# Negated maxima of the attention scores carried by three extra contraction rows, in place of selector matmuls

**Profile.** The page is one execution under the profiler, slowest core; times in us unless marked ns, Lnnn a source line. Parts: engine busy times, 40 slices in busy tenths (PEclk is TensorE's granted clock), DMA queues, the critical chain, the costliest instruction groups (busy, mean ns, idle before and its releaser), DMA issues.

```text
span 669.9 us, 10839 instructions
## 1 busy us (share of the span) xinstructions
PE 604.9 (90%) x4120; PEld 461.2 (69%) x4120; DVE 394.1 (59%) x752; ACT 292.3 (44%) x589; POOL 201.1 (30%) x186
## 2 busy tenths in 40 slices
PE   7668979789969799887999998999999999999995
PEld 3347756448537585664798887888778786789862
DVE  2566547652686526646301486666867878778623
ACT  0105323353113541246324466666666555647620
POOL 1005565262012611131100004344544333445411
PEclk9789989899979999999999997999999999999999
DMA  7695262002952248960008001000000000000000
GB/s 260 151 256 149 62 173 64 2 1 62 166 119 60 85 86 159 229 126 0 1 1 186 3 1 63 1 1 1 1 1 1 0 1 32 1 1 1 2 0 31
DMA packets 45426, 42.59 MB, mean 64 GB/s; under 512 B 21632, under 2 KB 33408, under 8 KB 45376
## 3 DMA queue, kind: packets, MB, share of 16 engines
q1 hardware_dynamic: 45376, 41.91, 25.8%
HBM read 35.73 MB, written 6.16 MB: 63 GB/s over the span
## 4 chain that ended last, share of the span: by engine, by line
PE 70%; DVE 15%; ACT 7%; issue 4%; DMA 1%; POOL 1%; SPq 0%; POOLq 0%; ACTq 0%; DVEq 0%
PE psum L1377 14%; PE psum L1660 6%; PE psum L1627 4%; PE psum L1383 4%; PE psum L1385 4%; PE psum L1384 4%; PE psum L1397 4%; PE psum L1451 3%; PE psum L1645 3%; PE psum L1646 2%; PE psum L1616 2%; PE psum L1647 2%; PE psum L1617 2%; DVE nmax L941 2%; PE psum L1618 2%
## 5 line engine op out<-in xcount | busy, mean ns | idle before, releaser
L800 POOL TENSOR_TENSOR att<-att,xrden 128x768 f32<-128x768 f32 x64 | 94.0, 1468 | 190.9 <-DVE xrden L1103 190.9
L1095 DVE TENSOR_REDUCE xnb<-psum 128x1 f32<-128x768 f32 x64 | 61.1, 954 | 24.6 <-PE psum L1618 24.5
L1197 ACT ACTIVATE att<-psum 128x1536 f32<-128x1536 f32 x32 | 46.4, 1450 | 61.8 <-PE psum L1460 45.6
L1338 ACT ACTIVATE att<-psum,xnb 128x768 f32<-128x768 f32 x64 | 57.9, 904 | 11.6 <-DVE xnb L1095 11.6
L813 POOL TENSOR_TENSOR stats<-stats,powers 128x1 f32<-128x1 f32 x24 | 16.0, 667 | 137.2 <-DVE stats L832 137.2
L1627 PE MATMUL psum<-identf,att 128*128 128x128 f32 x384 | 53.3, 275 | 3.4 <-DVE wxqlow_b L1112 3.3
L1458 PE MATMUL psum<-att 96*128 96x256 bf16 (+1 forms) x256 | 50.2, 250 | 5.7 <-ACT att L1197 3.0
L1451 PE MATMUL psum<-att 96*128 96x128 bf16 (+1 forms) x256 | 42.4, 256 | 8.7 <-DVE nmax L941 5.7
L1460 PE MATMUL psum<-npartT,tables 96*128 96x256 bf16 (+1 forms) x256 | 48.3, 249 | 0.0
L1627 PEld LDWEIGHTS psum<-identf,att 128*128 128x128 f32 x384 | 44.0, 141 | 5.5 <-issue 5.4
L1348 ACT ACTIVATE end<-psum 128x512 fp32r<-128x512 f32 x64 | 27.9, 488 | 45.2 <-PE psum L1627 44.9
(11 more groups left out here) (213 smaller groups left out, 1489.1 us busy)
## 6 DMA issues: line engine op xcount, KB each, us to landing
att<-feats SPq DMA_DIRECT2D x72, 128.0 KB, 4.0
feats<-att SPq DMA_DIRECT2D x36, 128.0 KB, 3.9
wts<-in_wxq SPq DMA_DIRECT2D x16, 144.0 KB, 2.6
wts<-in_wxo SPq DMA_DIRECT2D x4, 576.0 KB, 8.4
wts<-in_ctx SPq DMA_DIRECT2D x1, 2048.0 KB, 9.9
wts<-in_wo SPq DMA_DIRECT2D x2, 1024.0 KB, 8.5
wts<-in_wf SPq DMA_DIRECT2D x2, 1024.0 KB, 8.4
wts<-in_ctxT SPq DMA_DIRECT2D x1, 2048.0 KB, 10.4
```

The lines of the kernel that those rows point to most:

```text
L800: nc.gpsimd.tensor_tensor(v, v, xrden[:, u % 4:u % 4 + 1].to_broadcast([P, KEYS]), ALU.mult).then_inc(xnorm_ready, 1)
L1095: V.tensor_reduce(xnb[:, u % 4:u % 4 + 1], ps[:, 0:KEYS], AX.X, ALU.max, negate=True).then_inc(xnb_ready, 1)
L1338: release(A.activation(xprob[:, u % 2, :], ps[:, 0:KEYS], ACT.Exp, bias=xnb[:, u % 4:u % 4 + 1], accum_out=xden[:, t, h:h + 1]), name)
```

**Old kernel.**

| | before |
|---|---|
| time, median of 3 | 674.86 us (673.5 to 676.89) |
| profiled execution, its own time | 671.64 us |
| its span in the trace | 669.9 us |
| TensorE matmul busy | 604.9 us, 90% |
| VectorE busy | 394.1 us, 59% |
| ScalarE busy | 292.3 us, 44% |
| GpSimd busy | 201.1 us, 30% |
| granted TensorE clock, mean | 0.97 |
| chain that ended last | PE 70%, DVE 15%, ACT 7%, issue 4%, DMA 1%, POOL 1% |

**Reference program.**

```python
# layer 0: self attention, 32 heads of 16, 8 kv heads, RoPE, causal
qkv = einsum(x, w_qkv); q, k = rope(q), rope(k); k, v = repeat(k, 4), repeat(v, 4)
scores = q @ k.T * scale                      # scale = 1/sqrt(16)
attn = softmax(where(causal, scores, min))    # softmax over the keys
x = layernorm(x + (attn @ v) @ w_o)
x = layernorm(x + matmul(fake_quant(x), fake_quant(ctx)))
z = x @ W.T + b; m = sum_e p_e * (x @ A_e) @ B_e
x = layernorm(x + z + min(0.5 * |z| / (|m| + 1e-6), 1) * m)
# layer 1: self attention, 32 heads of 16, biases, causal
q, k, v = x @ Wq.T + bq, x @ Wk.T + bk, x @ Wv.T + bv
x = layernorm(x + softmax(causal(q @ k.T / sqrt(16))) @ v @ Wo.T + bo)
# cross attention (16 heads of 96, 4 kv heads) over [context, x], then a routed low-rank layer
x = layernorm(x + xattn(x, ctx)); x = layernorm(x + routed_lora(x))
```

**Modification.** The stacks of the "probs" matmuls get three more contraction rows, 96 to 98. In the keys these rows hold ones, written once at the start by VectorE. In the queries they hold the three bf16 parts of the negated maxima: after the copy to `npartT`, ScalarE issues three transfers per half, each of which takes 16 partitions of 512 bytes into one row of `qstack`. The first "probs" of a half waits for them, and the selector matmul is gone. `npart` and `npartT` shrink from 96 to 48 columns or rows. Some steps stand elsewhere in the lists of `AFTER`.

```diff
--- before.py
+++ after.py
@@ -63,6 +63,9 @@
 MID = 128.0
 Q_START, Q_END = 107, SEQ - 1
 KB = 256
+MP = 3
+AUG = STK + MP
+TWO_ONES = float(np.array([0x3F803F80], np.uint32).view(np.float32)[0])
 
 
 BANK = 512
@@ -75,15 +78,15 @@
 
 AFTER = {
         "first": [9, 11],
-        "start": [12, 13, 14, 16, 17, 19],
-        "ahead0": [0, 1, 3, 4, 5, 6, 7, 9, 10, 12, 12, 15],
-        "ctxq": [0, 3, 3, 3, 9, 26, 28, 28],
+        "start": [12, 14, 16, 17, 18, 20],
+        "ahead0": [0, 1, 3, 4, 4, 5, 5, 9, 10, 12, 14, 16],
+        "ctxq": [0, 2, 7, 7, 8, 16, 23, 23],
         "ahead": [1, 2, 5, 7, 7, 7, 18, 18, 18, 18, 18, 18, 19, 20, 22, 23, 23, 24, 34, 34, 35, 35, 35, 35, 35,
-        36, 37, 39, 39, 42],
-        "batch": [2, 2, 2, 3, 3, 3, 3, 6, 7, 9, 9, 12, 12, 13, 15, 15, 16, 16, 16, 16, 16, 19, 21, 22, 22, 22,
-        23, 23, 23, 23, 23, 23, 23, 23, 23, 23, 25, 26, 26, 26, 26, 27, 27, 27, 29, 29, 29, 29, 34, 35, 37, 37, 40, 40,
-        41, 41, 42, 42, 45, 45, 47, 47, 47, 47, 47, 48, 50, 50, 51, 54, 56, 57, 58, 58, 64, 64, 71, 77],
-        "batch1x": [2, 2, 5, 6, 6, 11, 16, 19],
+        35, 35, 35, 35, 38],
+        "batch": [2, 2, 2, 2, 2, 2, 2, 2, 5, 10, 10, 11, 12, 13, 15, 15, 16, 16, 16, 16, 16, 19, 21, 22, 22, 22,
+        23, 23, 23, 23, 23, 23, 23, 23, 23, 23, 25, 26, 26, 26, 27, 27, 27, 27, 29, 29, 29, 29, 34, 35, 37, 37, 40, 40,
+        41, 41, 42, 42, 45, 45, 47, 47, 47, 47, 47, 48, 49, 50, 51, 54, 56, 57, 58, 58, 64, 64, 71, 77],
+        "batch1x": [2, 2, 5, 5, 5, 14, 14, 19],
         "queries": [2, 4, 4, 4],
         "queries0": [12, 31, 48, 62, 87, 99, 114],
         "queries1": [84, 140, 141, 141, 153, 155, 162, 173, 178, 178, 183, 190, 201, 223, 230],
@@ -397,15 +400,14 @@
         res = sb("res", [P, 2, D])
         rest0 = res[:, :, :].rearrange("p i (c t) -> p i c t", t=SEQ)
         identf = sb("identf", [P, P])
-        tables_f = att[:, 56 * KB:56 * KB + 3 * P + H]
-        tables = sb("tables", [P, 3 * P + H], BF16)
+        tables_f = att[:, 56 * KB:56 * KB + 3 * P]
+        tables = sb("tables", [P, 3 * P], BF16)
         identb, causalQ, causalK = (tables[:, i * P:(i + 1) * P] for i in range(3))
-        pick = tables[0:STK, 3 * P:3 * P + H]
         onesb = sb("onesb", [P, P], BF16)
         rope = sb("rope", [P, TB, 2, HD])
         nmax = sb("nmax", [P, 2, TB, HALF])
-        npart = sb("npart", [P, 2, TB, STK], BF16)
-        npartT = sb("npartT", [STK, 2, SEQ], BF16)
+        npart = sb("npart", [P, 2, TB, MP * HALF], BF16)
+        npartT = sb("npartT", [MP * HALF, 2, SEQ], BF16)
         rden = sb("rden", [P, 2, HALF])
         stats = sb("stats", [P, NT, 10])
         qs = sb("qs", [P, 10])
@@ -450,6 +452,8 @@
         stacked = [sem(f"stacked{c}") for c in range(DC)]
         npart_ready = sem("npart_ready")
         masked = sem("masked")
+        kones_ready = sem("kones_ready")
+        shift_landed = [sem(f"shift_landed{i}") for i in range(2)]
         x_ready = sem("x_ready")
         xres_ready = sem("xres_ready")
         a1_ready = sem("a1_ready")
@@ -511,6 +515,16 @@
 
             eng.wait_ge(free[place[name][0]], place[name][1])
 
+        def shift_in(eng, L, b, half):
+
+            eng.wait_ge(shift_landed[half], 16 * MP * (L * B + b + 1))
+
+        def shift_out(dma, L, b, half):
+
+            for q in range(MP):
+                dma(qstack[STK + q:STK + q + 1, half * HALF:(half + 1) * HALF, :],
+                    npartT[q * HALF:(q + 1) * HALF, half, :]).then_inc(shift_landed[half], 16)
+
         def wait_xvalue(eng, t, n):
 
             if n % 2:
@@ -667,7 +681,7 @@
             for c in range(DC):
                 w(xT[:, c, :], chunks("xT")[:, c, :], f"xT{c}")
                 w(wqkv0[:, c, :], chunks("wqkv0")[:, c, :], f"wqkv0{c}")
-            w(tables_f, io["tables"], "tables")
+            w(tables_f, io["tables"][:, 0:3 * P], "tables")
             for dst, name in ((rope, "rope"), (identf, "identf"), (emask, "emask")):
                 w(dst[:], io[name], "consts")
             for i, name in enumerate(("s1", "z1", "s2", "z2")):
@@ -750,7 +764,6 @@
             arrived(pool, "tables")
             nc.gpsimd.tensor_copy(tables[:, :], tables_f).then_inc(tables_ready, 1)
             nc.gpsimd.memset(onesb[:, :], 1.0).then_inc(cleared, 1)
-            nc.gpsimd.memset(npart[:, :, :, :], 0.0).then_inc(cleared, 1)
             nc.gpsimd.memset(vaug[:, :, :, HD:], 1.0).then_inc(cleared, 1)
             link(nc.gpsimd.memset(powers[:, 0:2], 0.5))
             link(nc.gpsimd.memset(powers[:, 2:3], -0.5))
@@ -858,6 +871,8 @@
                 V.tensor_scalar(qs[:, 6:7], qs[:, 6:7], float(CTX), None, ALU.mult).then_inc(qs_ready, 1)
                 dve.wait_ge(qs_ready, 1)
 
+            V.memset(att[STK:AUG, 16 * KB:32 * KB], TWO_ONES).then_inc(kones_ready, 1)
+
             for st in steps:
                 k = st[0]
                 if k == "rope":
@@ -879,7 +894,7 @@
                     V.tensor_tensor(crs_h[:, :, :, 0:8], src[:, :, :, 8:16], over_heads(sin[:, 0:8]), ALU.mult)
                     V.tensor_tensor(crs_h[:, :, :, 8:16], src[:, :, :, 0:8], over_heads(sin[:, 8:16]), ALU.mult)
                     if t == 0:
-                        dve.wait_ge(cleared, 3)
+                        dve.wait_ge(cleared, 2)
                     link(V.tensor_copy(vaug[:, t, 0:KV0, 0:HD],
                                        ps[:, nh * HD:(nh + KV0) * HD].rearrange("p (h d) -> p h d", h=KV0)))
                     release(V.tensor_tensor(rot, rot, crs, ALU.add), name)
@@ -943,9 +958,7 @@
                 elif k == "shift":
                     _, L, b, half = st
                     released(dve, ("peak", L, b, half * NGH + NGH - 1))
-                    if L == 0 and b == 0:
-                        dve.wait_ge(cleared, 2)
-                    part = [npart[:, half, :, q * H + half * HALF:q * H + half * HALF + HALF] for q in range(3)]
+                    part = [npart[:, half, :, q * HALF:(q + 1) * HALF] for q in range(MP)]
                     m = nmax[:, half, :, :]
                     link(V.tensor_copy(part[0], m))
                     link(V.tensor_tensor(m, m, part[0], ALU.subtract))
@@ -1184,8 +1197,14 @@
                     v = ctxn[:, b, c, :]
                     A.activation(v, v, ACT.Identity, scale=qs[:, 9:10], bias=qs[:, 3:4]).then_inc(ctx_scaled, 1)
                 elif k == "peakT":
+                    _, L, b, half = st
                     ps = filled(act, st)
-                    release(A.activation(npartT[:, st[3], :], ps[0:STK].bitcast(BF16)[:, 0:SEQ], ACT.Copy), st)
+                    if L or b:
+
+                        shift_in(act, *divmod(L * B + b - 1, B), half)
+                    release(A.activation(npartT[:, half, :], ps[0:MP * HALF].bitcast(BF16)[:, 0:SEQ], ACT.Copy), st)
+                    released(act, st)
+                    shift_out(A.dma_start, L, b, half)
                 elif k == "probs":
                     _, L, b, g = st
                     i = (L * B + b) * NG + g
@@ -1437,8 +1456,9 @@
                         if g % 2 == 0 and g < 6:
                             pe.wait_ge(stacked0[b][g // 2], PARTS * 16)
                     if k == "probs" and g % NGH == 0:
-                        nm = ("peakT", L, b, g // NGH)
-                        released(pe, nm)
+                        if st == ("probs", 0, 0, 0):
+                            pe.wait_ge(kones_ready, 1)
+                        shift_in(pe, L, b, g // NGH)
                     ps = take(st)
                     half = g // NGH
                     for j in range(GH):
@@ -1455,10 +1475,8 @@
                             for kt in range(TB):
                                 n = SEQ - kt * P
                                 lo = j * SEQ if kt == 0 else 2 * BANK + j * P
-                                mm(ps[:, lo:lo + n], kstack[0:STK, kv, kt * P:(kt + 1) * P], qstack[0:STK, h, kt * P:SEQ],
-                                   start=True, stop=False)
-                                ins = mm(ps[:, lo:lo + n], pick[:, h:h + 1].to_broadcast([STK, P]), npartT[:, half, kt * P:SEQ],
-                                         start=False, stop=bool(L or b))
+                                ins = mm(ps[:, lo:lo + n], kstack[0:AUG, kv, kt * P:(kt + 1) * P], qstack[0:AUG, h, kt * P:SEQ],
+                                   start=True, stop=bool(L or b))
                                 if not (L or b):
                                     ins = mm(ps[:, lo:lo + P], identb[:, :], causalK[:, :], start=False, stop=True)
                     give(ins, st)
@@ -1467,7 +1485,7 @@
                     pe.wait_ge(npart_ready, (L * B + b) * 2 + half + 1)
                     ps = take(st).bitcast(BF16)
                     for tl in range(TB):
-                        ins = nc.tensor.transpose(ps[0:STK, tl * P:(tl + 1) * P], npart[:, half, tl, :], identb[:, :])
```

(1 more changed line is left out.)

**Predicted.** It took the attention layers (55 to 304 us) as bound mostly by TensorE's queue, otherwise by TensorE and ScalarE taking turns; -16 + 8.5 + 1 = -6.5 us, so 674.9 goes to about 668 us, range 660 to 675.

**Outcome.** Change in run time: +2.4%.

The changed kernel takes 689.75 us (687.87 to 691.91, four runs) against 675.88 us for the kernel before; the ratio is 1.0238, with a 95% interval of 1.0205 to 1.027. It is 2.4% slower, about 14 to 16 us, where 7 us faster were forecast.

What follows compares the result with a forecast made beforehand.

Steps and rivals of the forecast that it cites:

- 16 us gained on the path: Attention layers, 55 to 304 us: about three quarters of the 21 us of removed selector matmuls comes off the time.
- 8.5 us of waits for the transfers: Eight half-layers: first scores wait for three transfers of the maxima; 3 x 2.5 us, plus 1 us for the other five.
- 1 us for the rest: Rows written at the start and three issues per half on ScalarE add at most 1 us.
- The removed queue time: Selector matmuls on TensorE's queue: 0.66 us per group of four heads, 21 us over the 32 groups.
- about three halves being exposed at 2.5 us: About three halves, like that at 293 us, have nothing behind the copy; each waits 2.5 us, estimated 2 to 3.
- The forecast's own case against itself: Small transfers share engines with 128 KB stacking loads: eight halves at 4 us, 32 against 21 saved, near 686 us; slower 0.12.
- 99 contraction rows cost no more than 96: Score matmuls: contraction grows from 96 to 99 rows at the same number of columns, counted as free.

**Why the prediction was wrong.**

The prediction was 668 us with a range of 660 to 675; the kernel took 689.75 us. It set 16 us gained on the path against 8.5 us of waits for the transfers and 1 us for the rest. Timed with the old and the new step lists, with and without selectors and transfers, on one chip except for the change itself:

| | old step lists | new step lists |
|---|---|---|
| selector matmuls kept (no transfers) | 673.3 us | 692.6 us |
| selectors removed, no transfers, maximum not subtracted | 668.9 us | 679.3 us |
| selectors removed, with transfers | 689.7 us | the change: 689.8 us on another chip, 1.0238 times before |

The main cause is that the change puts a wait for DMA between the copied maxima and the scores of each half-layer and moves steps so that the first exponential of one half-layer comes 14.6 us after its maxima in place of 2.5 us, for a removal that is worth little. Taken one after another from the kernel before, removing the selectors gives 4.4 us, the new step lists then cost 10.4 us, and the transfers cost 10.6 us more, 16.6 us in all, where the changed kernel measured 14 us more by the medians and 16 us by the ratio. The prices depend on the order in which they are taken: with the old lists the transfers alone cost 20.9 us, and with the selectors kept the new lists alone cost 19.3 us. Two steps of the prediction failed outright: the 16 us gained, which were 4.4 to 6 us, and the new lists, which stood in the sum at nothing.

The distances between ScalarE's copies of the transposed maxima (first, third, fifth, seventh half), and from the seventh to the first weight split of the cross attention, place this in the traces:

| stretch | before | removed, no transfers, old lists | with transfers, old lists | removed, no transfers, new lists | changed |
|---|---|---|---|---|---|
| copy 1 to 3 | 33.1 us | 31.4 | 39.6 | 34.3 | 38.0 |
| copy 3 to 5 | 110.5 us | 109.9 | 110.5 | 110.6 | 110.3 |
| copy 5 to 7 | 78.6 us | 77.8 | 81.6 | 78.8 | 82.8 |
| copy 7 to the split | 30.3 us | 27.5 | 37.9 | 35.5 | 38.9 |
| sum | 252.6 us | 246.6 | 269.6 | 259.2 | 270.0 |

Point by point:

1. *The removed queue time was sized right, 0.66 us per group.* Where TensorE's scores and ScalarE's exponential took turns, the cadence fell from 3.04 to 2.38 us.

2. *That three quarters of it, 16 us, lies on the path: this step failed.* With the selectors removed, nothing put in their place and the step lists of before, the kernel gained 4.4 us by the medians and 5.9 us by the ratio, a fifth to under a third of the 21 us of queue time removed. The chain of waits of the kernel before already held no more than half of it: 10.7 us from 50 to 310 us. The gain sits in the first and last stretches of the table, 1.7 and 2.9 us. The busy share of 90% was read as a bound. From 88 to 198 us TensorE was busy 3.8 us less, while the stretch from the third copy to the fifth was only 0.6 us shorter. There the chain runs through the projections and other products (48 us of 110) and through steps of VectorE and GpSimd, the selectors are less than 1.9 us of it, and in all five versions in the table the stretch is 109.9 to 110.6 us long. The mean granted clock in this window also fell from 0.95 to 0.93, so part of the saved busy time is likely to have come back as slower matmuls; no run separates that share. With the new lists the same removal gave 13.3 us (692.6 to 679.3 us), not far from the 16 forecast, but only after these lists had cost 19.3 us. There too the gain sits in the first and the last stretch (5.5 and 6.0 us); why it is larger in them than with the old lists, no run here shows.

3. *That the new transfers cost 8.5 us, about three halves being exposed at 2.5 us: this step had the size of the changed kernel nearly right and its reason only in part.* In the changed kernel the transfers cost 10.6 us, where 8.5 us and 1 us for the issues and the rest were forecast, and TensorE stood until they landed in two halves, the fifth and the sixth, where the scores started 3.1 us after the copy's end. The size owes something to the new lists, which the forecast did not price; with the old lists the same transfers cost 20.9 us, more than twice the forecast. In that order TensorE's idle time ended with a transfer six times, 21.2 us in all, so 3.5 us each, part of it ahead of the copy's end. A wait holds more than a landing: the first two issues (0.51 and 0.61 us) and the landing of the third (1.87 us), which is 3.1 us from the copy to the scores in a quiet stretch. Beside other loads the landing itself grew: with the old lists to a median of 3.3 us at 74 us, beside six stacking loads of 128 KB, to 7.3 us at 95 us, beside six more and two weight loads of 1 MB, and to 4.9 us at 287 us, beside a load of 2 MB and the weights after it. With the transfers issued but not awaited, in the old order, the kernel took 672.0 us, so the wait is most of the cost, and ScalarE's time for the issues with the traffic is 3 to 5 us. Replacing three transfers by one took only 0.37 us off a wait in the trace, and gave 685.8 us, not clearly less than 689.7 us. The copy to the first exponential of each half shows how general the wait is:

| half | before | removed, no transfers, old lists | with transfers, old lists | removed, no transfers, new lists | changed |
|---|---|---|---|---|---|
| 1 | 3.0 us | 3.8 | 6.0 | 4.2 | 5.9 |
| 2 | 3.4 us | 3.2 | 7.2 | 2.4 | 4.0 |
| 3 | 14.5 us | 13.3 | 13.9 | 17.4 | 17.0 |
| 4 | 4.6 us | 4.3 | 4.7 | 5.3 | 5.4 |
| 5 | 3.2 us | 1.9 | 5.0 | 1.3 | 5.0 |
| 6 | 2.0 us | 1.3 | 5.0 | 1.3 | 5.0 |
| 7 | 2.5 us | 1.9 | 8.2 | 14.6 | 14.6 |
| 8 | 2.0 us | 1.3 | 5.0 | 0.8 | 2.3 |

With the old lists only the third and the fourth half had enough work behind the copy. With the new lists the transfers show at the fifth and the sixth half (3.7 us each) and at the first, the second and the eighth (1.5 to 1.7 us each), and at the seventh not at all, since the moved steps stand there longer than they take. The forecast's own case against itself, all eight halves standing for 4 us and 686 us in the end, came within 4 us of the time by luck: the transfers did not cost 32 us, the removal did not give 21 us, and the new lists were not in it.

The Trainium skill, "DMA: Bandwidth & Descriptors", section "Issuing engines are not separate DMA queues", says that transfers issued by different engines run on the same 16 DMA engines and interleave. By that, issuing from ScalarE gives no way past SyncE's loads; the landings of 1.9 us in quiet stretches and 3.3 to 7.3 us beside the loads agree.

4. *The new step lists were not costed at all, which left out a term of 10 us.* They put the four peak groups of the eighth half ahead of the first scores of the seventh, and these peaks share one PSUM slot with VectorE's 1.8 us reads. With the selectors kept and no transfer in the kernel, the new lists held the first exponential of the seventh half back until 15.9 us after the copy, against 2.5 us before, and the whole took 692.6 us. With the selectors removed the hold is 14.6 us, with the transfers and without them, so it is not the transfers' doing. The last stretch, which holds it, has 8.0 of the 12.6 us that the new lists add in the table; no run changed one list alone, so the rest is not placed. In the changed kernel the granted clock falls to 0.50 inside the hold, so a peak group of sixteen matmuls takes 2.1 us there in place of 1.15 us.

5. *That 99 contraction rows cost no more than 96: this held.* At full clock the eight score matmuls of a group took 0.83 us from first start to last end, and the cadence fell by exactly the selectors' share.

What stays open is how the losses of the clock and the waits divide. The mean granted clock between 50 and 330 us was 0.96 before and 0.86 after, and in the windows looked at it falls after TensorE has waited, but no run here held it up.

**What to carry to other kernels.**

Price a removal by the stretch it is in: queue time taken off a 90% busy engine is worth its length only where that engine, or a hand-over with it, ends last, and here that gave a fifth to under a third of it with the old step lists. The share of the removed instructions on the chain of waits, here half, would have been a nearer bound than the busy share. A DMA put between a producer and the next matmul in place of an on-chip operand costs issues plus landing at every use, here 3.1 us in a quiet stretch and 6.4 us beside a bulk load, so it needs that much independent work behind it each time. And when a list of steps is reordered to hide such a wait, check whether the steps moved forward share one buffer with a slower reader, since they then make the same gap themselves. Where two changes hide behind each other, as the waits and the moved steps do here, the price of one depends on whether the other is in, and a single removal does not tell it.

**What the runs showed of the hardware.**

- In the changed kernel a transfer of 8 KB from 16 partitions into one row took 0.51 to 0.61 us of ScalarE's queue to issue and landed 1.9 us later in quiet stretches; with the old step lists one issue took 1.79 us. Its median landing was 3.3 us beside six loads of 128 KB, 6.9 to 7.3 us beside six of these and two of 1 MB, and 4.9 us beside a load of 2 MB and weight loads.
- One transfer of 24 KB took 0.73 us to issue, and the scores started 2.71 us after its issue, against 3.09 us from the first issue with three of 8 KB.
- In the stretch of peak groups at 290 us, with TensorE busy 1.32 and then 0.22 us out of 2, the granted clock fell from 1.00 to 0.50 (2.4 to 1.2 GHz), and a matmul of 256 columns then held the queue for 0.21 us in place of 0.11 us, one of 128 columns for 0.11 us in place of 0.06 us.
